# Eight PSUM banks of an attention kernel shared out anew: three for scores, two for maxima

### What does this kernel compute?

```python
q = (jnp.einsum('bld,ed->ble', inp1, Wq) + bq).reshape(b, l1, HEAD_N, QK_HEAD)
k = (jnp.einsum('bmd,ed->bme', inp2, Wk) + bk).reshape(b, l2, HEAD_N, QK_HEAD)
v = (jnp.einsum('bmd,ed->bme', inp2, Wv) + bv).reshape(b, l2, HEAD_N, V_HEAD)
s = jax.nn.softmax(jnp.einsum('blhd,bmhd->blmh', q, k) * SCALE, axis=2)
res = jnp.einsum('blmh,bmhd->blhd', s, v)
denom = jnp.sqrt(jnp.sum(s * s, axis=2))[..., None]
res = res / denom
...
scores = _softmax(xt @ Wr, axis=-1)
G, idx = jax.lax.top_k(scores.T, k)
```

### What does the change do?

`MAXB` shrinks from three banks to two, `SCB` grows from two to three. Within a slot the second maxima matmul stays ahead of the weighted wave and the third moves behind it, to the fourth. In the opening chunk the leftover maxima start one group earlier. In the last chunk the first five blocks of spread scores go through two banks in place of three, in slots 4, 6 and 8 in place of 5 and 7, and ScalarE takes them in slots 5, 7 and 9.

```diff
-        MAXB, SCB, OB, MISC = bank[0:3], bank[3:5], bank[5], bank[6:8]
+        MAXB, SCB, OB, MISC = bank[0:2], bank[2:5], bank[5], bank[6:8]
...
-        LEFT = ((OPENING + 3, OPENING + 7), (OPENING + 7, len(FIRST_GROUPS)))
+        LEFT = ((OPENING + 2, OPENING + 6), (OPENING + 6, len(FIRST_GROUPS)))
...
-                act.activation(ex[:, (quad % 2) * 6 + n, :], SCB[n % 2][:, :], ACT.Exp, scale=scale)\
+                act.activation(ex[:, (quad % 2) * 6 + n, :], SCB[n % len(SCB)][:, :], ACT.Exp, scale=scale)\
...
-                        if slot == 6:
-                            take_spread(0)
-                            take_spread(2)
-                        if slot == 8:
-                            take_spread(4)
+                        if slot in (5, 7, 9):
+                            take_spread(slot - 5)
...
-                tally.wait(exp_done, filled - 2)
-                pe.matmul(SCB[n % 2][:, :], ks[:, pair, part * P:(part + 1) * P],
+                tally.wait(exp_done, filled - len(SCB))
+                pe.matmul(SCB[n % len(SCB)][:, :], ks[:, pair, part * P:(part + 1) * P],
...
-                    if 3 <= k < 5:
-                        pe.wait_ge(spread_ready, 3)
+                    if k in (2, 4):
+                        pe.wait_ge(spread_ready, k)
...
                     if k is not None:
-                        scores_for_maxima(k + 1, k + 3)
+                        scores_for_maxima(k + 1, k + 2)
                     if slot == 3 and parity == 0:
                         tally.wait(v_ready, tally.n["v_ready"])
                     if quad > 0 or has["finish"]:
                         weighted((quad - 1) % NQUAD, r)
                     if k is not None:
-                        scores_for_maxima(k + 3, k + 4)
+                        scores_for_maxima(k + 2, k + 4)
...
-                        if slot == 5:
-                            turn_scores(0, 3)
-                        if slot == 7:
-                            turn_scores(3, 5)
+                        if slot in (4, 6):
+                            turn_scores(slot - 4, slot - 2)
+                        if slot == 8:
+                            turn_scores(4, 5)
```

More of the change, by code:

```diff
@@ L780, in take_spread @@
                 act.wait_ge(spread_turned, k + 1)
-                act.activation(spread[:, k * CT:(k + 1) * CT], bank[k % 3 if k < 5 else k - 5][:, :],
+                act.activation(spread[:, k * CT:(k + 1) * CT], bank[k % 2 if k < 5 else k - 5][:, :],
                                ACT.Copy, scale=LIFT).then_inc(spread_ready, 1)
@@ L1106, in turn_scores @@
                 for k in range(first, end):
-                    if 3 <= k < 5:
-                        pe.wait_ge(spread_ready, 3)
+                    if k in (2, 4):
+                        pe.wait_ge(spread_ready, k)
                     for t in range(TPC):
-                        last = pe.transpose(bank[k % 3 if k < 5 else k - 5][:, t * P:(t + 1) * P],
+                        last = pe.transpose(bank[k % 2 if k < 5 else k - 5][:, t * P:(t + 1) * P],
                                             copies[:, k % 5 * TPC + t, :], ident)
@@ L1569, in take_spread @@
                 dve.wait_ge(spread_turned, k + 1)
-                dve.tensor_scalar(spread[:, k * CT:(k + 1) * CT], bank[k % 3 if k < 5 else k - 5][:, :],
+                dve.tensor_scalar(spread[:, k * CT:(k + 1) * CT], bank[k % 2 if k < 5 else k - 5][:, :],
                                   LIFT, None, ALU.mult).then_inc(spread_ready, 1)
```

### What did one profiled run look like?

The page is one execution under the profiler, slowest core; times in us unless marked ns, Lnnn a source line. Parts: engine busy times, 40 slices in busy tenths (PEclk is TensorE's granted clock), DMA queues, the critical chain, the costliest instruction groups (busy, mean ns, idle before and its releaser), DMA issues.

```text
span 765.5 us, 13042 instructions
## 1 busy us (share of the span) xinstructions
PE 705.1 (92%) x4035; PEld 477.4 (62%) x4035; DVE 599.4 (78%) x1300; ACT 393.1 (51%) x779; POOL 409.6 (54%) x433
## 2 busy tenths in 40 slices
PE   8699999999999989820999999999999999999996
PEld 4444445444544534510578888788887888878885
DVE  6776877977887875778897988969889698896762
ACT  3557576676768667353163461634616346163440
POOL 1254566766666566222608458285582855827215
PEclk9799999999999989975799999999999999999999
DMA  8553474637253560400307235062351623515203
GB/s 243 137 138 106 97 188 102 177 94 220 82 133 94 139 219 5 135 7 0 111 1 194 34 117 105 15 187 31 116 103 14 188 31 116 104 22 130 28 10 47
DMA packets 58697, 76.93 MB, mean 100 GB/s; under 512 B 7168, under 2 KB 46080, under 8 KB 58624
## 3 DMA queue, kind: packets, MB, share of 16 engines
q1 hardware_dynamic: 45888, 58.85, 27.3%
q0 software_dynamic: 12288, 16.79, 12.5%
q10 hardware_dynamic: 480, 0.79, 0.5%
HBM read 38.12 MB, written 16.78 MB: 72 GB/s over the span
## 4 chain that ended last, share of the span: by engine, by line
PE 78%; DVE 11%; issue 4%; POOL 3%; DMA 1%; ACT 1%; DVEq 0%; POOLq 0%; ACTq 0%
PE bank L1342 24%; PE bank L1360 15%; PE bank L1365 8%; PE bank L1042 5%; PE bank L1023 4%; PE bank L1060 3%; DVE maxes L1472 3%; PE bank L1065 3%; PE bank L1007 3%; PE bank L1056 3%; DVE copies L1730 2%; PE bank L1321 2%; PE bank L994 1%; POOL sq L1958 1%; PE bank L1080 1%
## 5 line engine op out<-in xcount | busy, mean ns | idle before, releaser
L1342 PE MATMUL bank<-xt,w1s 128*128 128x512 f32 x768 | 187.3, 398 | 0.0
L1360 PE MATMUL bank<-w2s,hid 128*128 128x512 f32 x512 | 183.9, 402 | 0.0
L1958 POOL TENSOR_TENSOR sq<-ex 128x512 f32<-128x512 f32 x128 | 138.5, 1100 | 78.2 <-ACT ex L732 77.8
L1342 PEld LDWEIGHTS bank<-xt,w1s 128*128 128x128 f32 x768 | 142.3, 188 | 31.2
L1365 PE MATMUL bank<-w2s,hid 128*128 128x256 f32 x512 | 133.3, 281 | 0.0
L935 ACT ACTIVATE hact<-bank,b1c 128x512 f32<-128x512 f32 x128 | 88.2, 689 | 85.0 <-PE bank L1342 83.7
L2064 POOL DMA_INDIRECT out_dram<-y,tok_now x64 | 114.9, 1796 | 14.7 <-issue 11.1
L1472 DVE TENSOR_REDUCE maxes<-bank 128x3 f32<-128x462 f32 (+1 forms) x192 | 101.2, 576 | 21.3 <-PE bank L1023 20.7
L2044 POOL TENSOR_TENSOR carrier<-carrier 128x1 f32<-128x1 f32 x72 | 32.1, 446 | 143.7 <-DVE tok_next L1845 100.0
L1360 PEld LDWEIGHTS bank<-w2s,hid 128*128 128x128 f32 x512 | 94.3, 188 | 17.9
L1365 PEld LDWEIGHTS bank<-w2s,hid 128*128 128x128 f32 x512 | 96.8, 189 | 4.6
(11 more groups left out here) (197 smaller groups left out, 1013.2 us busy)
## 6 DMA issues: line engine op xcount, KB each, us to landing
w1raw<-w_dram SPq DMA_DIRECT2D x8, 1024.0 KB, 5.2
w2raw<-w_dram SPq DMA_DIRECT2D x8, 1024.0 KB, 5.7
qs<-qhi SPq DMA_DIRECT2D x60, 128.0 KB, 3.1
ks<-kst SPq DMA_DIRECT2D x96, 48.0 KB, 2.0
xc<-x_dram SPq DMA_DIRECT2D x8, 512.0 KB, 4.1
xr<-x_dram SPq DMA_DIRECT2D x8, 512.0 KB, 4.8
out_dram<-x SPq DMA_DIRECT2D x8, 512.0 KB, 6.2
x2n_rows<-x2n SPq DMA_DIRECT2D x8, 512.0 KB, 3.4
```

What stands on the lines that cost most here:

```text
L1342: last = pe.matmul(HIDB[k % 4][:, :], w1s[a][:, at:at + P], xt[b][:, d, h * CT:(h + 1) * CT], start=(i == 0 and d == 0), stop=(i == 2 and ...
L1360: last = pe.matmul(YB[n % 2][:, :].rearrange("p (a d) -> p a d", a=2), hid[0][:, m, n * P:(n + 1) * P], w2s[:, :, m * D:(m + 1) * D], star ...
L1958: pool.tensor_tensor(sq[:, (quad % 2) * 4 + 2 * i + part, :], e, e, ALU.mult)\
```

### What were the times without the change?

| | before |
|---|---|
| time, median of 3 runs | 768.34 us |
| the profiled execution | 767.32 us, span 765.5 us |
| granted TensorE clock, mean | 0.963 |
| TensorE busy | 705.1 us (92%) |
| VectorE busy | 599.4 us (78%) |
| ScalarE busy | 393.1 us (51%) |
| GpSimd busy | 409.6 us (54%) |
| maxima matmuls, L1023 | 72.4 us busy, 192 of them |
| scores matmuls, L1042 | 75.2 us busy, 192 of them |
| reductions of the maxima, L1472 | 101.2 us busy, 576 ns each |

### What did the forecast say?

TensorE was taken to set the pace in the slots with maxima. Crossings 11 us, plus about 2 us for VectorE's other work, less 1 us for the third scores bank, gave +12 us: 780.5 us, range 773 to 788.

### Faster or slower?

Run time went up by 3.1%.

The changed kernel takes 791.1 us against 768.35 us for the kernel before, measured beside it: ratio 1.0309, 95% interval 1.0297 to 1.0321. It is slower by 22.7 us; forecast were 780.5 us with 788 as the upper end. The profiled execution has a span of 788.6 us (765.5 before) at a mean granted TensorE clock of 0.962 (0.963 before), so the clock has no part in it.

What follows compares the result with a forecast made beforehand.

Steps and rivals of the forecast that it cites:

- That the time gets longer: Whole kernel: slower by over 0.2%, chance 0.85; within 0.2% 0.05; faster by over 0.2% 0.10.
- the path is TensorE's: Slots that carry maxima: TensorE sets the pace, the chain of waits running from one of its matmuls to the next.
- The price of a crossing: Third maxima to next slot's first: round trip 1.18 us against 0.79 us without a wait, about 0.4 us each.
- The number of crossings: Five in each of seven chunks preparing maxima, 35 in all; some already wait for VectorE, so 28 x 0.4: 11 us.
- VectorE's other work: Where VectorE has other work in between, one buffer less costs about 2 us more in all.
- The third scores bank: Scores matmuls: the added bank takes away waits that are hardly on the chain, 1 us back.
- strongest way to the other side: Scores run ahead, exponentials and squares come earlier, crossing hides in TensorE's gaps: about 765 us; faster by over 0.2%: 0.10.

### Why was the prediction wrong?

**The main cause.** The changed kernel is 22.7 us slower (ratio 1.0309) because TensorE, which works in order, waits for VectorE to free one of only two banks of the maxima. With two banks for maxima, but three maxima ahead of the wave of a slot as before, the kernel took 779.55 against 767.1 us (ratio 1.0174). With the new order alone, two maxima ahead of the wave and three banks kept, it took 772.48 us (1.0076). Both together make 1.0309, about 0.6% more than the two parts added, some 4.5 us (give or take 2.5 us by the intervals) that need both. So more than half is the lost bank, a quarter the order, and the rest their meeting. No run took back the earlier start of the leftover maxima in the opening chunk or the new turning of the spread scores by itself; both stay in the part of the bank.

**That the time gets longer, and that the path is TensorE's: right.** The prediction took from the chain that TensorE sets the pace in these slots, and so every wait that enters there is added to the time.

**The price of a crossing: the wait was right, the restart was missing.** The prediction said that from the third maxima of a slot to the first of the next (a crossing) a bank's round trip of 1.18 us (matmul, reduction, start of the matmul that waits for the bank) meets a distance of 0.79 us, and put 0.4 us to each. In the last chunk with maxima, which has no statistics in its way and whose work on the masked keys ends in the first part of slot 4, slots 4, 5 and 6 grew from 2.80, 2.87 and 2.86 to 3.49, 3.19 and 3.42 us: 0.52 us on average. In slot 4 the round trip measured 1.21 us. The prediction had read the reduction as 0.53 us and the gap behind it as 0.13 us; in the chain they are 0.65 and 0.04 us, so the two misreadings cancel. The distance without a wait, in the kernel with the new order and three banks, was 0.69 us. So the hold itself is 0.52 us here; in slots 5 and 6, measured alike, it is 0.29 and 0.45 us, on average 0.42 us, as forecast. What the prediction did not count is the restart: the scores matmul behind the held maxima starts 0.32 us after it, and 0.21 us after it where nothing was held, and over the three slots that is 0.1 us more for each crossing.

The page "TensorE: Matmul & The Clock Gate" of the Trainium skill, section "Single matmul latency", gives (398 + N)/2.4 ns for a lone bf16 matmul at full clock, 358 ns for 462 columns. Its section "Back-to-back issue gap" gives N/2.4 + 2.5 ns for one behind another, 195 ns. The traces have 0.48 us for the held matmul and 0.21 us as a step of the stream, both on four-byte data; the second is close, the first is longer, and the measured times decide.

**The number of crossings: the discount was wrong.** The prediction counted 35 and priced 28, since some already waited for VectorE, and set 2 us beside them for VectorE's other work: 13 us. Slots 2 to 6, which hold the crossings, grew in chunks with statistics and masked keys too: by 15.2 us over chunks 1 to 6, 0.5 us for each of 30, and by 1.7 us in slots 3 to 6 of the opening chunk, 16.9 us together. Where TensorE already waits for VectorE, a bank less makes it wait longer. Nor is the crossing the only place: with the first maxima of a slot moved behind the transposes, away from the crossing, the kernel still took 786.0 against 767.1 us, only 0.54 of 3.09% came back, and slot 2 stayed at +3.4 us over six chunks. With two banks and the old order most of the loss stood in the first slots of the maxima, where no transposes of the outputs part the first maxima from the third.

**The end of the maxima: put at nothing.** With one reduction more behind the last wave, VectorE's negation of the maxima comes later, and there it meets GpSimd's squaring. It takes 1.08 us in place of 0.19, and TensorE, which wants the result in slot 8, waits. Slot 8 is 3.5 us longer over chunks 1 to 6 and 0.9 us in the opening chunk: 4.4 us that the prediction did not have. In the last of these chunks the wave before the wait ends near 252.49 us and the transposes of the negated maxima start at 252.94 us; by these times a negation shorter by 0.9 us would have been ready before the wave ended. Handed on a slot later, the finished maxima gave about 3 us back in the changed kernel (ratio 1.0268), and took the order alone from 1.0076 down to 1.0025. That the wait is there is shown by these runs; that the collision makes it rests on the traces, as no run kept the square away. Slot 7 is longer too, by 1.3 us over chunks 1 to 6, with the new order alone as with both.

**The start.** The opening chunk is one of the seven that the prediction counted. The stretch before the first wave was not in the sum and is 0.9 us longer; with three banks and the new order it was 1.0 us shorter, so the difference is no larger than what such stretches vary by.

**The third scores bank: no 1 us back is seen.** Taken away again in the changed kernel it left the ratio at 1.0306 (1.0279 to 1.0333) against 1.0309. The interval does not exclude 1 us, but slots 4 to 8 are the same to 0.1 us over six chunks. The prediction's strongest way to the other side, that scores which run ahead hide the crossing, is not borne out: TensorE takes its matmuls in the program's order, and the scores have no way ahead of a maxima that waits.

**The spread scores.** Their new turning over two banks goes with -0.8 us in the last chunk of the changed kernel, but with -1.4 to +0.7 us in others with the same code. No effect can be told. The 1.5 us behind the attention stay unexplained.

### What carries over to other kernels?

A buffer's cost is not the wait at one place: list for each write which read it waits for and what independent work of the in-order engine lies between, slot by slot; hold the round trip against it, and add the restart of the producer behind each wait. Where one slot has filler work and the next has not, two buffers may do in one and fail in the other. When a chain's last step moves later by half a microsecond, look also at what the other engines do at that moment.

### What did the runs show of the hardware?

A short VectorE operation between SBUF tensors waits out a GpSimd operation that has started: 128x64 took 1.08 us beside a square of 1.04 us that began 0.01 us earlier, against 0.19 us alone, and a piece of 26x128 took 1.05 us against 0.28. Reductions out of PSUM did not wait: in the changed kernel one that ran beside a square kept 0.64 us.

```profile
249.08 0.64 DVE L1469 TENSOR_REDUCE maxes<-bank 128x3 f32<-128x462 f32 x1 [0.41 <-PE bank L1020]
249.10 1.04 POOL L1955 TENSOR_TENSOR sq<-ex 128x512 f32<-128x512 f32 x1 [2.16 <-ACT ex L732]
```

The page "SBUF — State Buffer" of the Trainium skill, section "SBUF: two separate sides", says that VectorE and GpSimd share a pair of ports under an exclusive lock for the whole instruction, for VectorE operations in a two-port mode or with two SBUF inputs, and that "the other fully blocks". The traces agree for the piece of 26x128, which has two SBUF inputs: 0.28 becomes 1.05 us. The negation has one input, and no row shows whether it ran in a two-port mode, but it waits alike: 0.19 becomes 1.08 us, the rest of the square and not a share of it.
